# A two-layer gated cross-attention block: second FFN in plain fp32, denominators in four strips, head mixing with alternating halves

## The diff under test

In the second FFN the products run in plain fp32 on the dequantised weights; GpSimd adds the four row blocks of the weights and one product with ones follows. GpSimd's second addition waits for `wq1_done`, its additions for the first FFN's column sums wait for `prob_sum_done`. The denominators of the first attention become four strips of 32 rows, copied by ScalarE and turned with small products behind the numerators. The query bias of the second attention is added by VectorE in both halves. The head mixing alternates the two row halves. The mixing of the low-rank experts and the turning of the first FFN's input are each split in two, the copies of `a_rows` go to ScalarE, and the mean's product `u` goes ahead of the maxima.

```diff
+            act.wait_ge(u_ready, 1)
+            A(u_neg[:], bank[1][:, 0:P], ACT.Copy, scale=-1.0).then_inc(u_done, 1)
...
+            act.wait_ge(den_ready, 1)
+            A(den[:], bank[5][:, 0:T // 2], ACT.Copy).then_inc(den_done, 1)
+            act.wait_ge(mix_ready, 1)
+            A(a_rows[:], bank[3][0:LROWS, 0:T // 2], ACT.Copy).then_inc(a_rows_done, 1)
...
-            for k in W_ORDER:
-                weight_high(k)
...
-            act.wait_ge(q1_ready, 1)
-            A(flat(q1[:, 0:2, :]), q1_half[0], ACT.Copy).then_inc(q1_low_done, 1)
...
-                A(flat(x3t_hi[:, 2 * i:2 * i + 2, :]), x3t_half[i], ACT.Copy).then_inc(x3t_hi_done, 1)
+                A(flat(x3t[:, 2 * i:2 * i + 2, :]), x3t_half[i], ACT.Copy).then_inc(x3t_done, 1)
...
             def denominators(b):
                 pe.wait_ge(prob_sum_done, b + 1)
-                for k in range(KC):
-                    last = mm(bank[5][:, PB * k + b:PB * k + b + 1], prob_sum[:, b, cols(k)], ones[:, 0:1], start=True, stop=True)
-                last.then_inc(den_ready, 1)
+                for h in range(2):
+                    strip = bank[5][R * (PB * b + h):R * (PB * b + h) + R, 0:T // 2]
+                    last = mm(strip, ones[:, 0:R], prob_sum[:, b, HALF[h]], start=True, stop=True)
+                return last
...
+            weighted_values(2, 4)
+            weighted_values(3, 5).then_inc(num_ready, 1)
             pe.wait_ge(ones_done, 1)
             denominators(0)
-            weighted_values(2, 4)
-            weighted_values(3, 5).then_inc(num_ready, 1)
-            denominators(1)
+            denominators(1).then_inc(den_ready, 1)
...
+            mix_experts((0, 1))
             pe.wait_ge(num_done, 1)
             for h in range(2):
                 for j in range(2):
                     last = turn(num_t[h][:, cols(j)], num[:, cols(2 * h + j)], ident)
                 last.then_inc(num_t_ready, 1)
...
+            pe.wait_ge(den_done, 1)
+            strip_rows = ident.rearrange("p (s r) -> p s r", r=R)[:, :, 0]
+            for j in range(2):
+                last = mm(bank[5][:, 4 * j:4 * j + 4], den[:, cols(j)], strip_rows, start=True, stop=True)
+            last.then_inc(den_t_ready, 1)
+            mix_experts((2, 3)).then_inc(mix_ready, 1)
...
-            pe.wait_ge(bq1_done, 1)
-            mm(q1_half[0].rearrange("p (c d) -> p c d", c=2), ones[0:1, :],
-               bq1_s[0:1, :].unsqueeze(1).broadcast_to([1, 2, P]), start=True, stop=False)
             pe.wait_ge(x2_done, 2)
-            keep_warm(1, 7)
+            keep_warm(2, 7)
...
-            for n, k in enumerate(W_ORDER):
-                pe.wait_ge(w1_hi_done, n + 1)
-                mm(bank[3], ones_r[:], w1_hi[:, k, :], start=(n == 0), stop=False)
-            for n, k in enumerate(W_ORDER):
-                pe.wait_ge(w1_lo_done, n + 1)
-                last = mm(bank[3], ones_r[:], w1_lo[:, k, :], start=False, stop=(n == KC - 1))
-            last.then_inc(u1_ready, 1)
+            keep_warm(3, 3)
+            pe.wait_ge(w1_added, 3)
+            mm(bank[3], ones[:], w1_sum[:], start=True, stop=True).then_inc(u1_ready, 1)
...
-                for b in range(PB):
-                    for h in range(H // 2):
+                for h in range(H // 2):
+                    for b in range(PB):
                         last = mm(mixed_half[hf][rows(b), cols(h, C)], prob1n[rows(b), hf, h % 2, h // 2, :], wo1_g[rows(b), :],
                                   start=True, stop=True)
...
+            pe.wait_ge(w1_dve_done, 2)
+            pe.wait_ge(w1_pool_done, 2)
+            pe.wait_ge(x3t_done, 1)
+            for h in range(2):
+                under_weight(h, (0, 1), x3t, w1, first=True)
+            pe.wait_ge(x3t_done, 2)
+            for h in range(2):
+                under_weight(h, (2, 3), x3t, w1, last=True).then_inc(f1_ready, 1)
...
-            dve.wait_ge(q1_ready, 2)
-            v.tensor_tensor(q1[:, 2:4, :], q1_half[1].rearrange("p (c d) -> p c d", c=2),
-                            bq1_s[:].unsqueeze(1).broadcast_to([P, 2, P]), ALU.add).then_inc(q1_high_done, 1)
+            for i, biased in enumerate((q1_low_done, q1_high_done)):
+                dve.wait_ge(q1_ready, i + 1)
+                v.tensor_tensor(q1[:, 2 * i:2 * i + 2, :], q1_half[i].rearrange("p (c d) -> p c d", c=2),
+                                bq1_s[:].unsqueeze(1).broadcast_to([P, 2, P]), ALU.add).then_inc(biased, 1)
...
             for h in range(2):
                 v.scalar_tensor_tensor(out=y3c[:, FFN_PART[h]], in0=bank[3][:, FFN_PART[h]], scalar=shift_g[3][:],
                                        in1=y3[:, FFN_PART[h]], op0=ALU.mult, op1=ALU.add).then_inc(y3c_done, 1)
+            for h in range(2):
                 dve.wait_ge(y3c_done, h + 1)
                 dve.wait_ge(f1_ready, h + 1)
...
             pool.wait_ge(kern_in, 16)
+            pool.wait_ge(prob_sum_done, 2)
...
-            weight_low(0)
+            pool.wait_ge(w1_pool_done, 2)
+            g.tensor_tensor(w1_half[:, 0, :], w1[:, 1, :], w1[:, 2, :], ALU.add).then_inc(w1_added, 1)
             inverse_root(2)
-            weight_low(1)
-            weight_low(2)
-            weight_low(3)
+            pool.wait_ge(wq1_done, 1)
+            pool.wait_ge(w1_dve_done, 2)
+            g.tensor_tensor(w1_half[:, 1, :], w1[:, 0, :], w1[:, 3, :], ALU.add).then_inc(w1_added, 1)
+            pool.wait_ge(w1_added, 2)
+            g.tensor_tensor(w1_sum[:], w1_half[:, 0, :], w1_half[:, 1, :], ALU.add).then_inc(w1_added, 1)
```

More of the change, by code:

```diff
@@ L39 @@
 FFN_PART = [slice(0, T // 2), slice(T // 2, T)]
-W_ORDER = (1, 2, 0, 3)
 A_WQ, A_WK, A_BQ = 0, P, P + V1C
@@ L118, in flamingo_pair @@
         ones = sb("ones", [P, P])
-        ones_r = sb("ones_r", [P, P], F32R)
         table_try = sb("table_try", [P, 1])
@@ L147, in flamingo_pair @@
         v0 = sb("v0", [P, KC, PB, C])
-        rec = sb("rec", [P, KC, PB])
+        u_neg = sb("u_neg", [P, P])
+        den = sb("den", [P, T // 2])
+        rec = sb("rec", [P, 2, PB, 2])
         bv0_g = sb("bv0_g", [P, P])
@@ L186, in flamingo_pair @@
         w1 = sb("w1", [P, KC, T])
-        w1_hi, w1_lo = sb("w1_hi", [P, KC, T], F32R), sb("w1_lo", [P, KC, T], F32R)
-        x3t_hi, x3t_lo = sb("x3t_hi", [P, KC, P], F32R), sb("x3t_lo", [P, KC, P], F32R)
+        w1_half = sb("w1_half", [P, 2, T])
+        w1_sum = sb("w1_sum", [P, T])
+        x3t = sb("x3t", [P, KC, P])
         y3 = sb("y3", [P, T])
@@ L208, in flamingo_pair @@
         tr_done, u_ready = sem("tr_done"), sem("u_ready")
+        u_done, den_done, den_t_ready = sem("u_done"), sem("den_done"), sem("den_t_ready")
         cb_hi0_done, cb_hi1_done = sem("cb_hi0_done"), sem("cb_hi1_done")
@@ L237, in flamingo_pair @@
         u1_ready = sem("u1_ready")
-        w1_made = [(w1_dve_done, 1), (w1_pool_done, 1), (w1_pool_done, 2), (w1_dve_done, 2)]
-        w1_hi_done, w1_lo_done = sem("w1_hi_done"), sem("w1_lo_done")
-        x3t_ready, x3t_hi_done, x3t_lo_done = sem("x3t_ready"), sem("x3t_hi_done"), sem("x3t_lo_done")
+        w1_added = sem("w1_added")
+        x3t_ready, x3t_done = sem("x3t_ready"), sem("x3t_done")
         y3_done, y3c_done, f1_ready, x4_done = sem("y3_done"), sem("y3c_done"), sem("f1_ready"), sem("x4_done")
@@ L268, in _ @@
             sp.dma_start(bv0_row[:], a["bv0"]).then_inc(bv0_in, 16)
-            for i in range(LORA_PARTS):
+            for i in range(2):
                 sp.dma_start(lora_ab[:, i, :], a["lora_ab"][:, i, :]).then_inc(lora_in[i], 16)
             sp.dma_start(xt_in[:], a["xt"]).then_inc(xt_inn, 16)
+            for i in range(2, LORA_PARTS):
+                sp.dma_start(lora_ab[:, i, :], a["lora_ab"][:, i, :]).then_inc(lora_in[i], 16)
             sp.dma_start(kern[:], a["kern"]).then_inc(kern_in, 16)
@@ L343, in _ @@
             A(num[:], bank[0], ACT.Copy).then_inc(num_done, 1)
+            act.wait_ge(den_ready, 1)
[3 more added lines that the diff above has]
+            for h in range(2):
+                A(b_stack[MIXED, HALF[h]], bank[3][LROWS + R * h:LROWS + R * h + R, 0:T // 2], ACT.Copy).then_inc(b_done, 1)
             act.wait_ge(q_in, 16)
@@ L347, in _ @@
                 A(q_f32[:, k - 1, :], q8[:, k, :], ACT.Copy).then_inc(q_f32_done, 1)
-            act.wait_ge(mix_ready, 1)
-            for h in range(2):
-                A(b_stack[MIXED, HALF[h]], bank[3][LROWS + R * h:LROWS + R * h + R, 0:T // 2], ACT.Copy).then_inc(b_done, 1)
             def gated_bias(i, g):
@@ L358, in _ @@
             gated_bias(1, GF1)
-            def weight_high(k):
-                act.wait_ge(*w1_made[k])
-                A(w1_hi[:, k, :], w1[:, k, :], ACT.Copy).then_inc(w1_hi_done, 1)
             act.wait_ge(z_ready, 1)
@@ L418, in _ @@
             keep_warm(7, 0)
-            keep_warm(2, 0, T // 2)
+            keep_warm(4, 0, T // 2)
             pe.wait_ge(pack_a_zero, 1)
@@ L493, in _ @@
             pe.wait_ge(max_done, 1)
-            keep_warm(2, 1)
```

(58 more changed lines are left out.)

## The program it belongs to

```python
x = x + jnp.tanh(g_xattn[0]) * _L0_xattn_ref(_layernorm(x), ctx_4096, ...)
x = x + jnp.tanh(g_ffn[0]) * _L0_ffn_ref(_layernorm(x), ...)
x = x + jnp.tanh(g_xattn[1]) * _L1_xattn_ref(_layernorm(x), ctx_4096, ctx_4096, ...)
x = x + jnp.tanh(g_ffn[1]) * _L1_ffn_ref(_layernorm(x), ...)

def _L0_xattn_ref(x, init, Wq, bq, Wk, bk, Wv, bv):   # B, C, T = 4, 64, 512
    q = jnp.einsum('dc,bct->btd', Wq, init) + bq
    k = jnp.einsum('dc,bct->bdt', Wk, init) + bk[None, :, None]
    attention = jax.nn.softmax(jnp.einsum('btd,bds->bts', q, k), axis=-1)
    v = jnp.einsum('oc,bct->bto', Wv, x) + bv
    return jnp.einsum('bts,bsc->bct', attention, v)

def _L0_ffn_ref(...):      # x @ kernel + bias + two low-rank terms, one mixed from 16 by a gate
def _L1_xattn_ref(...):    # 8 heads of 64 columns, 64x64 softmax for each head, then Wo and bo
def _L1_ffn_ref(x, quantized_weights, scale_values, bias):
    w_fp = dequantize(quantized_weights, scale_values)   # int8 times one scale for 64 values
    return jnp.einsum('bsi,oi->bso', x, w_fp) + bias
```

## Where the time went without the edit

| | us |
|---|---|
| median of 3 runs | 56.47 (54.87 to 58.02) |
| profiled execution, its own time | 54.53 |
| its span, slowest core | 52.7 (cores 49.6 to 52.7) |
| PE busy in the span | 45.9 (87%) |
| DVE / ACT / POOL busy | 34.4 / 25.3 / 24.6 |
| chain that ended last: PE / DVE / ACT / DMA | 53% / 20% / 7% / 7% |

### Its profile

The page is one execution under the profiler, slowest core; times in us unless marked ns, Lnnn a source line. Parts: engine busy times, 40 slices in busy tenths (PEclk is TensorE's granted clock), DMA queues, the critical chain, the costliest instruction groups (busy, mean ns, idle before and its releaser), DMA issues.

```text
span 52.7 us, 926 instructions; the slowest of 8 cores (49.6 to 52.7 us)
## 1 busy us (share of the span) xinstructions
PE 45.9 (87%) x342; PEld 29.6 (56%) x342; DVE 34.4 (65%) x73; ACT 25.3 (48%) x55; POOL 24.6 (47%) x31
## 2 busy tenths in 40 slices
PE   4998999999989899999999999995999899996000
PEld 2335437639768328286567488821786696895000
DVE  2403982999619999608768999949575807997200
ACT  1907249955798930075193279660559351400000
POOL 5801804799207409995003996559960004820000
PEclk9999999999999999999999999999999999999975
DMA  0479988999999999996200000000000000000320
GB/s 0 98 265 266 274 192 149 214 323 308 224 357 317 261 289 338 306 357 277 93 31 0 0 0 0 6 0 0 0 0 12 6 0 0 0 0 0 122 82 8
DMA packets 2965, 6.82 MB, mean 129 GB/s; under 512 B 816, under 2 KB 1392, under 8 KB 2704
## 3 DMA queue, kind: packets, MB, share of 16 engines
q1 hardware_dynamic: 2672, 6.36, 41.4%
q10 hardware_dynamic: 288, 0.39, 2.4%
HBM read 6.49 MB, written 0.26 MB: 128 GB/s over the span
## 4 chain that ended last, share of the span: by engine, by line
PE 53%; DVE 20%; ACT 7%; DMA 7%; issue 3%; POOL 1%; DVEq 0%
PE banks L470 7%; DMA pack_a<-in_pack_a 7%; DVE w L752 6%; PE banks L441 5%; PE banks L659 5%; ACT prob L330 4%; PE banks L477 4%; PE banks L433 4%; PE banks L530 4%; PE banks L628 3%; PE banks L416 3%; PE banks L636 3%; DVE wq_s L785 2%; ACT prob L388 2%; PE banks L455 2%
## 5 line engine op out<-in xcount | busy, mean ns | idle before, releaser
L416 PE MATMUL banks<-const-bfloat16-1.0 128*128 128x512 bf16 (+1 forms) x16 | 6.2, 502 | 0.8 <-PEq L1003 0.8
L871 POOL TENSOR_TENSOR rstd<-var_eps,neg_half 128x1 f32<-128x1 f32 x4 | 2.2, 556 | 7.0 <-DVE var_eps L688 7.0
L705 DVE TENSOR_REDUCE neg_max<-banks 128x2 f32<-128x1024 f32 x4 | 4.6, 1217 | 1.2 <-PE banks L441 1.2
L918 POOL TENSOR_TENSOR w_lo<-w,w_hi 128x512 fp32r<-128x512 f32 x4 | 5.0, 1272 | 0.4 <-ACT w_hi L363 0.4
L535 PE MATMUL banks<-kern,x1t 128*128 128x256 f32 x16 | 4.5, 392 | 0.0
L330 ACT ACTIVATE prob<-banks 128x1024 f32<-128x1024 f32 (+1 forms) x5 | 4.1, 854 | 0.6 <-PE banks L456 0.6
L911 POOL TENSOR_TENSOR kern_half<-kern 128x512 f32<-128x512 f32 x2 | 3.3, 1650 | 2.1 <-DMA kern<-in_kern 2.1
L416 PEld LDWEIGHTS banks<-const-bfloat16-1.0 128*128 128x128 bf16 x16 | 1.9, 128 | 4.0 <-issue 4.0
L470 PE MATMUL banks<-prob,v 128*64 128x512 f32 x16 | 3.9, 605 | 0.2 <-ACT prob L330 0.2
L937 POOL TENSOR_TENSOR y<-x,bias_g 128x256 f32<-128x256 f32 x2 | 1.4, 728 | 5.1 <-DVE x L830 5.1
L724 DVE TENSOR_TENSOR pair_sum<-prob 128x512 f32<-128x512 f32 x4 | 3.6, 917 | 0.1
(11 more groups left out here) (139 smaller groups left out, 107.4 us busy)
## 6 DMA issues: line engine op xcount, KB each, us to landing
lora_ab<-in_lora_ab SPq DMA_DIRECT2D x4, 512.0 KB, 9.1
kern<-in_kern SPq DMA_DIRECT2D x1, 1024.0 KB, 13.6
q_scale<-in_q_scale SPq DMA_DIRECT2D x1, 1024.0 KB, 16.5
bias_rows<-in_bias_rows SPq DMA_DIRECT2D x1, 512.0 KB, 13.4
pack_c<-in_pack_c SPq DMA_DIRECT2D x1, 321.0 KB, 13.8
ctx<-in_ctx ACTq DMA_DIRECT2D x1, 256.0 KB, 3.5
x_in<-in_x SPq DMA_DIRECT2D x1, 256.0 KB, 3.4
xt_in<-in_xt SPq DMA_DIRECT2D x1, 256.0 KB, 10.8
```

The lines of the kernel that those rows point to most:

```text
L416: mm(bank[b][:, 0:width], idle_stationary, idle_moving[:, 0:width], start=True, stop=True)
L705: v.tensor_reduce(neg_max[:, b, 2 * g:2 * g + 2], pair(b, g)[:], AX.X, ALU.max, negate=True).then_inc(max_done, 1)
L918: g.tensor_tensor(w1_lo[:, k, :], w1[:, k, :], w1_hi[:, k, :].bitcast(F32), ALU.subtract).then_inc(w1_lo_done, 1)
```

## On the chip

The kernel now needs 6.9% less time.

| | before | after |
|---|---|---|
| median, us | 55.67 (54.58 to 58.02, 4 executions) | 51.02 (50.54 to 51.13, 4 executions) |
| profiled execution, its own time | 54.53 | 51.05 |
| its span, slowest core | 52.7 (cores 49.6 to 52.7) | 49.2 (cores 48.1 to 49.2) |
| PE busy in the span | 45.9 | 43.0 |
| DVE / ACT / POOL busy | 34.4 / 25.3 / 24.6 | 31.9 / 23.9 / 22.6 |

The ratio is 0.9307, with a 95% interval of 0.9196 to 0.9418: faster.

A forecast was written before the change was run, and what follows sets the result against it. No engine is full throughout; one dependent chain through PE, DVE, ACT and POOL sets the end. Gains of 1.05 + 0.1 + 0.3 + 0.2 + 0, about 1.6 us, were summed; forecast 54.6 us, range 52.9 to 56.0.

The forecast's parts named there:

- The wait that keeps GpSimd's weight additions off wq_s: Scale of second attention's query weights: 1.28 us beside GpSimd's pass, 0.22 for bq_s without; chain should gain about 1.05 us.
- Denominators from strips: First attention: four strips, estimated 0.45 us, and transposing products, about 0.5, replace eight-pass groups of 0.98; 0.3 us counted.
- Alternating head mixing: Head mixing, 1.70 us before: alternating halves lets passes overlap; 0.2 us counted, since the second half waits for its probabilities.
- Moving the query bias to VectorE: Second attention's queries: dropping the bias matmul and moving both biases to VectorE, perhaps 0.1 us more.
- The last FFN in fp32: Last FFN: 16 fp32 passes 0.2 us longer than 24 fp32r, second y3c (0.40 us) leaves the tail; even, 0.
- single executions of the kernel scatter by 3 us, which widens the range: Whole kernel: 3 us scatter of single executions, used only to widen the range; no gain counted.
- The rival named in the forecast: Last FFN: PE without column-sum passes at half clock, 3.48 us doubling, time near 58.3 us; chance of slower 0.07.

## Review

### Why the prediction was wrong

The forecast was 54.6 us, range 52.9 to 56.0, faster; measured were 51.02 us and a ratio of 0.93. The forecast's terms add up to 1.65 us, which from the 56.47 us of the kernel before gives 54.8; its last 0.2 us has no term.

The direction held, and the chain's largest term. The wait that keeps GpSimd's weight additions off wq_s, the scale of the query weights: forecast 1.05 us, measured 0.99 on the chain, and lost again when that wait alone was taken out (52.09 us instead of 51.02 and, measured again, 50.91; wq_s 1.28 us instead of 0.28). The Trainium skill, page "SBUF — State Buffer", section "SBUF: two separate sides", says that VectorE in a two-port mode and GpSimd share a port pair as an exclusive lock, and the later one blocks fully. The trace agrees: without the wait, wq_s ended 0.09 us after the GpSimd addition that had started 0.07 us before it. Denominators from strips: forecast 0.3 us; the stretch that holds them gained 0.22, with 0.64 us for the strips where 0.45 was estimated and 0.51 for the small turning products where 0.5 was. The same stretch holds the split expert mixing and the new order of the input loads, and no run took these apart. Alternating head mixing: 0.2 forecast, 0.27 measured from the first maximum to x3. Moving the query bias to VectorE: 0.1 forecast; from the first query product to the first maximum the two kernels take the same 1.87 us, so nothing. The last FFN in fp32, forecast even, cost 0.31 us from x3 to the last addition: its 16 passes took 3.67 us, 0.229 each instead of the estimated 0.218, and became the last thing that the final addition waits for. With 0.11 from the stretch ahead of wq_s the chain gained 1.28 us; the sum had said 1.6.

The step that failed is "single executions of the kernel scatter by 3 us, which widens the range". That scatter was taken as noise around a fixed kernel; it was time that this kernel lost, and that the change stopped losing; the forecast put nothing down for that. On the slowest cores of the two traces it is 2.22 of 3.50 us, more than the chain:

- 1.45 us is the way of the output to memory, 3.60 us before and 2.15 after. TensorE's instruction list was long enough for a third instruction load of 16 KB near the end. On four of the 16 traced cores of the old list it started 0.27 to 1.15 us after the first store packet, and on each of them 13 or 18 store packets (18 is one DMA engine's share) came late; on the other twelve none was late. The change shortens the list (TensorE's passes go from 342 to 326) and the load is gone.
- 0.77 us is the opening. Two of eight cores of the kernel before still ran all of their first eight wide passes at about half rate, in 1.97 us; on the other six these took 1.08 to 1.73. The change puts four constant products instead of two ahead of the first load. Over all traces, 3 of 32 cores with the short opening have TensorE's first clock record, of full clock, only at 9.3 to 10.0 us; with the long one none of 46 has it later than 6.8. What picks the late cores is not shown.

The main cause of the measured outcome is time that the kernel before lost outside the chain, above all the late stores behind the third load (1.45 of the 3.50 us between the two traced executions), with the freed wq_s (0.99) and the opening (0.77) behind it. The kernel before with its TensorE list shortened and kept busy took 52.70 us (51.80 to 53.27) against 54.20 (52.72 to 56.80) on the same chip, with no late store, though these ranges overlap; with the opening lengthened as well it took 52.18 (52.14 to 52.45), below every execution of the kernel before. The products left out are worth 0.12 of that. The changed kernel, on another chip, is 1.27 us lower still, about the chain. The long opening alone left 53.34 against 53.32 us: in the traced execution a late store then set the end, at 51.8 us on one core while six others lay between 49.7 and 50.3. The time is that of the slowest of eight cores, so either loss counts when it falls on any one of them. How much of it an execution pays differs: the fastest ones of the two kernels, 52.08 and 50.53 us on one chip, are only 1.55 us apart.

The rival named in the forecast, TensorE at half its clock in the last FFN, did not come: the granted clock stays at nine tenths or more in all slices. That it was a real danger is seen in the old kernel with its column sums left out and too little put in their place: the granted clock fell to a mean of 0.57, and the head mixing took 2.30 instead of 1.70 us. With GpSimd's wait for wq_s taken out, one core of eight had a clock of 0.50 for 3.4 us, and its chain took 0.6 us longer than on the others.

Open: a changed kernel with 20 short products more on TensorE's list took 51.39 us instead of 50.91. Its third load came 3.4 to 4.2 us after the first store packet, so no store was late and the spans were no longer; the time beyond the slowest span rose to 1.90 to 2.52 us, where every execution of a kernel with two instruction loads in its trace has 1.74 to 1.86. So a longer list did not bring the late stores back, and why the later load costs time is not shown. Also open is the rest of the first measurement: its medians lie 4.65 us apart, the traced executions 3.48, and the slowest executions of the kernel before (56.47 and 58.02 us) left no trace.

### What to carry to other kernels

When a program on eight cores scatters by several per cent, read the cores apart before calling it noise: the slowest core's span, cut into stretches, says where it differs from its neighbours, and such a loss can be removed. Count the instruction loads in the profile's DMA view and see whether one falls among the last stores; a shorter list can move it out. And time an addition on GpSimd so that it does not start just ahead of a VectorE operation like wq_s on the chain: here one wait was worth 1.0 us on the chain.

### What the hardware showed that was not expected

- The third instruction load, 16 KB, lasts 0.9 to 1.9 us, and data packets wait for it: 18 of 288 store packets, as many as one of 16 DMA engines moves, began within 0.02 us of its end on three cores, and the later store landed there after 3.2 to 3.6 us instead of 1.7 to 1.9.
- The clock row of the profile's page reads full in the opening microseconds of cores whose passes run at about half rate (1.97 us for eight passes instead of 1.08), because the trace has no clock record there: the first, of full clock, starts at 9.91 and 10.03 us on the two late cores and at 3.5 to 6.5 us on the others. Ahead of the first record the rate has to be read off the passes. The Trainium skill, page "TensorE: Matmul & The Clock Gate", section "What's actually happening", says that the throttled clock is the default and activity releases it; the passes of the opening agree.
- TensorE busy for 1.92 of 3.40 us was followed by a mean granted clock of 0.57 over the next 4 us, and 1.64 of 3.30 us in another kernel by 0.50 over the next 3.4 us; in the first of the two, constant products in the same gaps kept it full.
